# One down-projection tile moved from the last full step of a fused transformer layer into its tail step

## What was changed

Step 15 does no longer multiply the last of block 14's four output tiles (HELD = 3). The last step multiplies it after WO and ahead of its transposes, into a bank of its own job "D3"; its copy, norm, add and store go into the last step too. `cut` spreads step 15's remaining down products over the same slots. In the last step x is loaded into `xin` ahead of time and the residual is kept there, so that `late` keeps block 14's. The last step's down tile 0 is split into 27 products that wait for 9 of h's 11 pieces, and 5 that wait for all. The last step's four tiles are finished by `y_last` on VectorE, with the mean of the attention norm taken from `xin` beforehand, in place of `y_norm` on VectorE and `y_add` on GpSimd.

```diff
+FFN_JOBS = {"WO": 0, "D3": 4, "F": 5, "D": 5 + 2 * MI}
+HELD = NT - 1
-def cut(slot):
+def cut(slot, nxt=True):
     todo = ALL_PRODUCTS - D_TAIL - F_FIRST
-    return F_FIRST + int(todo * sum(PER_SLOT[:slot]) / sum(PER_SLOT) + 0.5)
+    at = F_FIRST + int(todo * sum(PER_SLOT[:slot]) / sum(PER_SLOT) + 0.5)
+    if nxt or at <= UP_PRODUCTS:
+        return at
+    down = ALL_PRODUCTS - D_TAIL - UP_PRODUCTS
+    return UP_PRODUCTS + int((at - UP_PRODUCTS) * (down - D_PRODUCTS) / down + 0.5)
...
+        def residual(att):
+            return x1 if att else xin
...
@@ TensorE
+            def down_terms(i):
+                tt = terms(lambda s, m: ht[:, s, m, P * i:P * i + P], lambda s, m: wdn[:, s, m, :], MI - 1)
+                return tt + [(ht[:, s, MI - 1, P * i:P * i + P], wdn[:, 0, MI - 1, :]) for s in range(2)]
             def step(t, att, ffn, nxt):
+                limit = ALL_PRODUCTS if nxt else ALL_PRODUCTS - D_PRODUCTS
...
+                if not att:
+                    open_job(t, j["D3"])
+                    pe.wait_ge(sem["hl"], val("hl", t, 0))
+                    products(bank(t, j["D3"])[:, :], down_terms(HELD)).then_inc(sem["dense"], 1)
...
-                    for i in range(NT):
+                    ffn_down(0, 0, D_PRODUCTS - 5)
+                    ffn_down(0, D_PRODUCTS - 5, D_PRODUCTS)
+                    for i in range(1, NT):
                         ffn_down(i, 0, D_PRODUCTS)
...
-                        run(cut(slot), cut(slot + 1))
+                        run(cut(slot, nxt), cut(slot + 1, nxt))
...
-                    run(cut(NS), ALL_PRODUCTS)
+                    run(cut(NS, nxt), limit)
@@ VectorE
+                def y_last(i):
+                    link(t, nc.vector.tensor_scalar(stage[:, i % 2, :], stage[:, i % 2, :], mv["lo"][:, i, 0:1], None,
+                                                    ALU.subtract))
+                    linked(t)
+                    dve.wait_ge(sem["rs"], val("rs", t, norm_of_y(i, att, nxt)))
+                    nc.vector.scalar_tensor_tensor(stage[:, i % 2, :], stage[:, i % 2, :], rs["lo"][:, i:i + 1],
+                                                   xin[:, i, :], ALU.mult, ALU.add).then_inc(sem["po"], 1)
...
                 if not att:
+                    y_copy(HELD, j["D3"])
+                    y_moments(HELD, j["D3"])
                     for m in range(MI):
                         gate(m)
                         up(m)
                         h_high(m)
+                        if m == 0:
+                            y_norm(HELD, 3, ve["ln1"][:, HELD:NT])
+                        if MI - NT <= m:
+                            i = m - (MI - NT)
+                            link(t, nc.vector.tensor_scalar(xin[:, i, :], xin[:, i, :], ve["ln2"][:, i:i + 1], None,
+                                                            ALU.subtract))
+                            linked(t)
                     for i in range(NT):
-                        y_copy(i)
-                        y_moments(i)
-                        y_norm(i)
+                        y_copy(i, j["D"] + i)
+                        y_moments(i, j["D"] + i)
+                        y_last(i)
...
+                    if not nxt:
+                        link(t, nc.vector.tensor_copy(ve["ln1"][:, HELD:NT], ve["ln2"][:, HELD:NT]))
@@ GpSimd
                 if not att:
+                    power(t, "lo", 3, HELD, NT)
                     for m in range(MI):
                         h_low(m)
+                        if m == 0:
+                            y_add(HELD)
                     for i in range(NT):
-                        power(t, "lo", norm_of_y(i, nxt), i, i + 1)
-                        y_add(i)
+                        power(t, "lo", norm_of_y(i, att, nxt), i, i + 1)
@@ SyncE
+                        elif part == 1:
+                            sp.wait_ge(sem["pv"], val("pv", t, X_STAGES))
+                            sp.dma_start(xin[:, :, :], rows(x[t, :, :])).then_inc(sem["xres"], 16)
...
+                if not att:
+                    sp.wait_ge(sem["po"], val("po", t, 1))
+                    sp.dma_start(out[t - 2, P * HELD:L, :], stage[:, HELD % 2, :]).then_inc(sem[f"out{HELD % 2}"], 16)
```

More of the change, by code:

```diff
@@ L40 @@
 COUNTS = {
-    "dense": (0, 13, 43, 43), "freev": (0, 9, 35, 35), "freea": (0, 4, 8, 8), "spare": (0, 4, 4, 4),
+    "dense": (0, 13, 43, 42), "freev": (0, 9, 35, 34), "freea": (0, 4, 8, 8), "spare": (0, 4, 4, 4),
     "sparefree": (0, 4, 4, 4), "hi": (0, 13, 13, 13), "xt": (0, 64, 64, 0),
@@ L46 @@
     "oh": (0, 4, 4, 4), "ol": (0, 4, 4, 4), "kst0": (0, 48, 48, 48), "kst1": (0, 48, 48, 48), "kst2": (0, 48, 48, 48), "kst3": (0, 48, 48, 48), "qstk0": (0, 48, 48, 48), "qstk1": (0, 48, 48, 48), "qstk2": (0, 48, 48, 48), "qstk3": (0, 48, 48, 48), "qstk": (0, 192, 192, 192), "xin": (16, 16, 16, 0),
[3 rows of a table removed]
-    "hl": (0, 0, 11, 11), "chain": (8, 31, 68, 52), "guess": (0, 2, 2, 2), "series": (0, 14, 14, 14),
[3 rows of a table added]
+    "hl": (0, 0, 11, 11), "chain": (8, 31, 68, 48), "guess": (0, 2, 2, 2), "series": (0, 14, 14, 14),
 }
@@ L53 @@
 BOTH_JOBS = {"WO": 0, "C": 4, "Q": 5, "K": 7, "Q1": 11, "V": 13, "F": 17, "D": 17 + 2 * MI}
-FFN_JOBS = {"WO": 0, "F": 4, "D": 4 + 2 * MI}
-TAKES = {"WO": "a", "C": "v", "Q": "v", "K": "v", "Q1": "v", "V": "a", "F": "v", "D": "v"}
+FFN_JOBS = {"WO": 0, "D3": 4, "F": 5, "D": 5 + 2 * MI}
+TAKES = {"WO": "a", "C": "v", "Q": "v", "K": "v", "Q1": "v", "V": "a", "F": "v", "D": "v", "D3": "v"}
 HALF = H * NT // 2
+HELD = NT - 1
 AHEAD = 46
@@ L72, with norm_of_y @@
 X_BEFORE = 3
-def norm_of_y(i, nxt):
-    return i + (4 if nxt and i else 3)
+def norm_of_y(i, att, nxt):
+    return i + (4 if nxt and i or not att else 3)
 def norm_of_x(ffn):
@@ L132, in act_units, with done, up_done, down_done @@
     return sum(1 for n in ACT_UNITS if n <= u)
[L135 to L147, removed]
+def done(products, nxt):
+    return next((s for s in range(NS) if cut(s + 1, nxt) >= products), NS) if products > F_FIRST else -2
+def up_done(m, up, nxt):
+    return done(GU_PRODUCTS * (2 * m + up + 1), nxt)
+def down_done(i, nxt):
+    return done(UP_PRODUCTS + (D_PRODUCTS + D_FIRST, 2 * D_PRODUCTS, 3 * D_PRODUCTS, 4 * D_PRODUCTS)[i], nxt)
 def layer_program(nc, x, wq_down, wq_up_t, wkv_down_t, k_up_t, v_up_t, wo_t, gu_packed, gu_scales,
@@ L397, in open_job @@
                 elif "F" in j and n >= j["F"]:
-                    taken(pe, t, (j["V"], j["V"] + 1, j["V"] + 3)[n - j["F"]] if "V" in j else (1, 2, 0)[n - j["F"]])
+                    taken(pe, t, (j["V"], j["V"] + 1, j["V"] + 3)[n - j["F"]] if "V" in j else (1, 2, j["D3"])[n - j["F"]])
                 elif n >= 4:
@@ L405, in open_job @@
                         pe.wait_ge(sem["oh"], val("oh", t, 0))
+                    elif t == B:
+                        taken(pe, t, -1)
                     else:
@@ L539, in ffn_down @@
                         open_job(t, n)
-                    tt = terms(lambda s, m: ht[:, s, m, P * i:P * i + P], lambda s, m: wdn[:, s, m, :], MI - 1)
-                    tt += [(ht[:, s, MI - 1, P * i:P * i + P], wdn[:, 0, MI - 1, :]) for s in range(2)]
+                    tt = down_terms(i)
                     pe.wait_ge(sem["hl"], val("hl", t, (b + 2) // 3))
@@ L631, in step @@
                 if ffn:
-                    run(0, cut(0))
+                    run(0, cut(0, nxt))
                 if isinstance(t, int) and t == 0:
@@ L818, in step @@
                         for m in range(MI):
-                            if m and slot == max(0, up_done(m, 0) + 1):
+                            if m and slot == max(0, up_done(m, 0, nxt) + 1):
                                 tanh(m)
@@ L1040, in finish_logs, with y_copy, y_moments @@
                     nc.vector.tensor_tensor(h3, log, h2, ALU.subtract).then_inc(sem["mh"], 1)
-                def y_copy(i):
-                    n = j["D"] + i
+                def y_copy(i, n):
                     dve.wait_ge(sem["dense"], val("dense", t, n + 1))
-                    dve.wait_ge(sem[f"out{i % 2}"], val(f"out{i % 2}", t, 16 * (i // 2)))
+                    if not att and n == j["D3"]:
+                        dve.wait_ge(sem["out1"], val("out1", t, 0))
+                    else:
+                        dve.wait_ge(sem[f"out{i % 2}"],
+                                    val(f"out{i % 2}", t, 16 * (i // 2) + (16 if i % 2 and not att else 0)))
                     nc.vector.tensor_tensor(stage[:, i % 2, :], bank(t, n)[:, :], down_row[:, :],
                                             ALU.mult).then_inc(sem["freev"], 1)
-                def y_moments(i):
-                    taken(dve, t, j["D"] + i)
+                def y_moments(i, n):
+                    taken(dve, t, n)
                     moments(t, "lo", lambda i: stage[:, i % 2, :], [i])
@@ L1061, in y_moments, with y_norm @@
                     nc.vector.scalar_tensor_tensor(q, var, 1.0 + EPS, q, ALU.mult, ALU.add).then_inc(sem["ve"], 1)
```

(58 more changed lines are left out.)

## The program it belongs to

```python
# layernorm: over the last axis, eps 1e-5, no weights
x = x + layernorm(attention(layernorm(x)))
x = x + layernorm(ffn(layernorm(x)))

def attention(a):               # 16 heads of 32, causal, ALiBi
    q = a @ Wq_down.T @ Wq_up.T         # through rank 384
    c = a @ Wkv_down.T                  # rank 128
    k, v = c @ k_up, c @ v_up
    s = q @ k.T / sqrt(32) - slope[h] * abs(i - j), causal
    return softmax(s) @ v @ Wo.T

def ffn(a):                     # weights from 4-bit codes with scales, I = 1408
    gate, up = split(a @ w_gu.T)
    y = (silu(gate) * up) @ w_down.T
    return y / sqrt(mean(y * y) + 1e-6)
```

## Baseline

| what | value |
|---|---|
| time, median of 3 runs | 2368.43 us (2367.01 to 2368.8) |
| the profiled execution's own time | 2369.24 us |
| its span in the profile | 2367.5 us |
| granted TensorE clock, mean | 0.988 |
| TensorE (PE) busy | 2304.5 us, 97% |
| VectorE (DVE) busy | 1649.7 us, 70% |
| ScalarE (ACT) busy | 1346.4 us, 57% |
| GpSimd (POOL) busy | 683.7 us, 29% |
| chain that ended last | PE 89%, DVE 4%, ACT 2%, issue 2% |

### Profiler output for the unedited kernel

The page is one execution under the profiler, slowest core; times in us unless marked ns, Lnnn a source line. Parts: engine busy times, 40 slices in busy tenths (PEclk is TensorE's granted clock), DMA queues, the critical chain, the costliest instruction groups (busy, mean ns, idle before and its releaser), DMA issues.

```text
span 2367.5 us, 37627 instructions
## 1 busy us (share of the span) xinstructions
PE 2304.5 (97%) x12590; PEld 1041.4 (44%) x12590; DVE 1649.7 (70%) x4461; ACT 1346.4 (57%) x3749; POOL 683.7 (29%) x948
## 2 busy tenths in 40 slices
PE   7699999999999999999999999999999999999988
PEld 3344444444444444444444444444444444444433
DVE  7867677667767767776776767766776776777443
ACT  4847466474745647466574746647475564746610
POOL 7522323122231313323132232312223131332312
PEclk8799999999999999999999999999999999999989
DMA  6030221403122130221303022140312204022000
GB/s 154 20 78 13 72 54 38 89 20 73 36 66 60 36 91 19 58 51 49 77 20 96 13 72 54 38 89 19 70 39 64 63 33 92 21 57 52 28 10 18
DMA packets 162591, 124.50 MB, mean 53 GB/s; under 512 B 85967, under 2 KB 136271, under 8 KB 162383
## 3 DMA queue, kind: packets, MB, share of 16 engines
q1 hardware_dynamic: 161534, 121.32, 20.7%
q10 hardware_dynamic: 864, 0.79, 0.2%
HBM read 38.42 MB, written 16.78 MB: 23 GB/s over the span
## 4 chain that ended last, share of the span: by engine, by line
PE 89%; DVE 4%; ACT 2%; issue 2%; POOL 1%; DMA 1%; SPq 0%; POOLq 0%; DVEq 0%; ACTq 0%
PE dense L411 66%; PE psO L619 6%; PE psO L411 4%; PE score L605 4%; PE low L588 3%; PE score L588 3%; DVE st_ln L857 1%; PE low L605 1%; ACT arena L803 1%; PE low L509 1%; POOL rs_ln L1241 1%; PE score L509 1%; ACT score L729 1%; POOL arena L1417 0%; PE dense L426 0%
## 5 line engine op out<-in xcount | busy, mean ns | idle before, releaser
L411 PE MATMUL dense<-arena,wgu 128*128 128x512 f16 x3872 | 922.8, 379 | 0.9 <-DVE arena L959 0.9
L411 PEld LDWEIGHTS dense<-arena,wgu 128*128 128x128 f16 x3872 | 374.9, 97 | 399.9 <-issue 9.7
L411 PE MATMUL dense<-wdn,arena 128*128 128x512 f16 x2048 | 517.4, 379 | 2.6 <-POOL arena L1354 2.6
L1354 POOL TENSOR_TENSOR arena<-late,arena 128x512 f16<-128x512 f32 x176 | 203.3, 1155 | 846.2 <-DVE arena L995 635.8
L1170 DVE CUSTOM_DVE_ANT_0 low<-low,mmax 128x128 f32<-128x128 f32 (+3 forms) x672 | 278.6, 435 | 209.6 <-PE low L588 209.3
L729 ACT ACTIVATE low<-low,ncol 128x128 f32<-128x128 f32 (+3 forms) x672 | 300.4, 447 | 117.3 <-DVE ncol L1170 108.7
L803 ACT ACTIVATE arena<-score 128x512 f32<-128x512 f32 (+3 forms) x672 | 280.1, 438 | 140.6 <-PE score L605 140.2
L729 ACT ACTIVATE score<-score,ncol 128x384 f32<-128x384 f32 x352 | 214.2, 609 | 143.2 <-DVE ncol L1170 142.5
L411 PEld LDWEIGHTS dense<-wdn,arena 128*128 128x128 f16 x2048 | 192.5, 98 | 180.9 <-issue 9.3
L1170 DVE CUSTOM_DVE_ANT_0 score<-score,mmax 128x384 f32<-128x384 f32 x352 | 214.5, 648 | 73.8 <-PE score L588 70.4
L1417 POOL TENSOR_SCALAR_AFFINE_SELECT arena<-arena 128x512 f32<-128x512 f32 x240 | 169.8, 707 | 255.5 <-ACT arena L803 255.5
(11 more groups left out here) (212 smaller groups left out, 2776.5 us busy)
## 6 DMA issues: line engine op xcount, KB each, us to landing
qst<-arena SPq DMA_DIRECT2D x384, 64.0 KB, 2.1
kst<-arena SPq DMA_DIRECT2D x186, 128.0 KB, 2.6
xin<-x SPq DMA_DIRECT2D x16, 1024.0 KB, 5.4
late<-x SPq DMA_DIRECT2D x64, 256.0 KB, 2.8
out<-late SPq DMA_DIRECT2D x64, 256.0 KB, 2.0
qst<-mrow SPq DMA_DIRECT2D x96, 8.0 KB, 1.9
wgu<-wo_t SPq DMA_DIRECT2D x1, 1024.0 KB, 13.3
wgu<-wq_down SPq DMA_DIRECT2D x1, 768.0 KB, 4.7
```

The lines of the kernel that those rows point to most:

```text
L411: ins = nc.tensor.matmul(dst, w, a, start=first and k == 0, stop=last and k == len(tt) - 1)
L1354: nc.gpsimd.tensor_tensor(ht[:, 1, m, :], tb[:, m % 2, :], ht[:, 0, m, :], ALU.subtract).then_inc(sem["hl"], 1)
```

## Measured

The edit hardly moved the run time (-0.19%).

The changed kernel takes 2363.91 us (median of 16 runs, 2360.92 to 2365.35) against 2368.11 us for the kernel before (median of 16, 2365.78 to 2371.7). The ratio is 0.9981, 95% interval 0.9975 to 0.9988: 4.5 us faster by the ratio and 4.2 us by the medians, where 10.8 us were forecast.

What follows compares the result with a forecast made beforehand. TensorE was taken to bound the kernel, except in the last step's 10.8 us idle stretch during two layer norms. Gains of 4.3 + 2.6 + 1.4 + 2.5 = 10.8 us gave 2357.6 us, between 2354 and 2362.5 us.

Steps and rivals of the forecast that it cites:

- The clock: Last step, transposes and later products: clock may stay up as the idle stretch shrinks to about 4 us; 2.5 of 2.9 us counted.
- Step 15: Step 15 gets back 4.3 us of the moved tile's 6.9 us, with about 1.5 and 1.1 us lost.
- The rest: Step 15's other slots: row maxima released just in time by ScalarE, and its exponentials in the last slots, lose about 1.1 us.
- The moved tile itself: Last step after the output projection: the 6.9 us tile fits TensorE's 10.8 us idle stretch and costs nothing there.
- The feared delay of the gate products: Last step: held tile's VectorE copy and moments delay first gates, step 15 gives nothing; about 2370 us; slower given 0.02.
- The head start of the last step's first down tile: Last step's first down tile: 27 products run ahead and cover the 2.62 us wait for h's end; 2.6 us gained.
- The tail: End of the last step: GpSimd's 1.26 us add and a small VectorE step leave the chain; 1.4 us gained.

## Review

### Why the prediction was right or wrong

The forecast was 2357.6 us, 10.8 us faster; the changed kernel took 2363.9 us, 4.5 us faster. The main cause of the difference is a wait that the change itself puts ahead of the last step's output projection, and that the forecast put at nothing.

- **The wait at the projection's opening: missed.** The forecast looked for a place for the moved tile behind the projection, found it, and took the opening of the projection to be unchanged. But moving a tile out of step 15 changes which tile last used each PSUM bank, and the change makes the first three of the projection's tiles wait for the last down tile's copy, which stands on VectorE behind the split of the last attention result. TensorE waits 2.60 us, and the products behind the gap run partly at 1.2 GHz, 7.67 us instead of 6.00: 4.34 us in all. With each bank waiting for its own last reader the kernel took 2360.5 and 2361.1 us in two comparisons instead of 2363.9, and the stretch from the last attention products to the projection's last ones took 3.7 us less. With the same wait added to the kernel before, that one took 4.5 us more.
- **The clock: the condition wrong, the size nearly right.** The forecast said that the clock would stay up because the idle stretch ahead of the transposes shrinks to about 4 us, and counted 2.5 us for it; this was the second step that failed. The stretch did shrink, to 4.29 us, and the clock was still at 1.00 through it, but it fell about a microsecond into the transposes and was at 1.2 GHz for some 7 us (mean 0.61 over the transposes' 3.9 us and 0.96 over the gate products' 52.1 us). The transposes gave back 0.75 us, the gate products nothing. With each bank's own wait and with 18 matmuls that nothing reads in the stretch, the clock stayed at 2.4 GHz and the median fell by another 2.7 us, to 2357.8 us. Transposes and gate products then took 55.5 us, against 58.7 in the kernel before (its 2.62 us wait for the down tile taken off): 3.2 us, where the forecast had worked out 2.9 and counted 2.5. The condition was taken from one fall, 5.2 us into one idle stretch. Counted from the start of the idle stretch, the fall came after about 5.1 us in the changed kernel, with the transposes already running, and after about 2.8 us in the kernel with 11 unread matmuls ahead of the projection. So the length of a gap did not settle when the clock falls: a gap of 2.60 us was followed by a low clock, and one of 4.3 us left it at 1.00 to its end in one profile and not in another (0.82). The Trainium skill, in "TensorE: Matmul & The Clock Gate", Part 1: The HAM clock gate, says that the activity window behind this clock is free-running and does not reset when a kernel starts; this case's traces fit that, with these different outcomes of gaps of one length (1.00 and 0.82).
- **Step 15: right in sum, a little low.** Of the moved tile's 6.9 us, 4.3 were to come back; 5.17 did. The forecast lost 1.5 us between the last row maximum and the first score product that reads the second half of the row logarithms, because the chain behind that score would not move. This term was too large: 9 products left this stretch (1.95 us), it became 1.24 us shorter (12.93 to 11.69), so 0.7 us were lost, and the score no longer waits for the DMA. The rest lost 1.1 us, as forecast. The row maxima are through 1.0 us sooner, counted from the step's start. New waits show the squeeze: the transposed logarithms wait 0.57 us for VectorE, and a row maximum waits 0.68 us for ScalarE.
- **The moved tile itself: right.** It fits behind the projection, and the first transpose comes 12.01 us after the projection's last products against 11.69. The 0.32 us arise ahead of the first norm's power on GpSimd; their cause is not shown. The feared delay of the gate products did not come: the first waits 0.95 us for its transposes before and after.
- **The head start of the last step's first down tile: right.** 2.6 us forecast, 2.60 us in the trace; alone in the kernel before, it made the time 2.3 us shorter.
- **The tail: right, a little high.** 1.14 us instead of 1.4. In it GpSimd's power for the last tile's norm now overlaps a VectorE instruction, and takes 0.71 us instead of 0.55.

5.17 - 4.34 - 0.32 + 0.75 + 2.60 + 1.14 = 5.0 us, the difference of the two profiles. Of the 5.8 us that this lacks to the forecast, 4.34 are the wait and the products behind it, and 1.75 the clock at the transposes and gate products; the rest nearly cancels. With the wait mended and the clock held up, the forecast time is met (2357.8 against 2357.6 us), but only by 18 added matmuls that the forecast did not have.

### What to carry to other kernels

Whoever moves a job between steps that share rotating buffers moves the last reader of each buffer too: follow every wait at the opening of the next jobs, each with its own buffer, ahead of the place where the job goes as well as behind it. An idle stretch on TensorE has to be priced with the slower products behind it: here a gap of 2.6 us cost 4.3. A saving that hangs on the clock staying up should count in part only, unless the stretch is filled.

### What the runs showed of the hardware beyond that

- The clock can fall behind a short gap rather than in it. In the changed kernel the gap is from 2244.0 to 2246.6 at 1.00, and then the busy stretches are at 0.64 and 0.50 until about 2250.4. With 11 unread matmuls in the gap the same products ran at 1.00 (5.99 us instead of 7.67).
- Filling an idle stretch paid at one place and not at another. 18 matmuls of 512 columns, read by nobody, ahead of the transposes made the kernel 2.7 us faster by the medians. The 11 ahead of the projection sped up the products behind them by 1.7 us, but the time fell by only 0.4 us: in the profiled execution the clock fell earlier in the next idle stretch and the transposes took 0.75 us more.
- The 16 times of the changed kernel fall into two groups with nothing between them: five from 2360.92 to 2362.05 us at a mean clock of 0.990 or 0.991, and eleven from 2363.53 to 2365.35 us at 0.987 to 0.989. The profile (2364.03 us) is of the second group. Which stretch makes the difference is not shown.
- Profiles of one kernel's code can be shifted against each other before the place of the change: step 15 begins between 2108.08 and 2110.08 us in seven profiles whose work up to there is the same, while from there to the last products with v it takes 140.1 to 140.4 us in the three with four down tiles and 135.2 us in the four with three. So the stages above are measured from step 15's first product and not from the span's start.
